# Local attention regrouped: a step of 128 tokens and eight heads becomes a unit of two heads and 512 tokens, with data moved between partitions by DMA

**Trace summary.** The page is one execution under the profiler, slowest core; times in us unless marked ns, Lnnn a source line. Parts: engine busy times, 40 slices in busy tenths (PEclk is TensorE's granted clock), DMA queues, the critical chain, the costliest instruction groups (busy, mean ns, idle before and its releaser), DMA issues.

```text
span 4754.4 us, 172350 instructions
## 1 busy us (share of the span) xinstructions
PE 4399.8 (93%) x72592; PEld 2966.4 (62%) x72592; DVE 3708.3 (78%) x5024; ACT 3033.4 (64%) x5271; POOL 2729.1 (57%) x1682
## 2 busy tenths in 40 slices
PE   4889859999889999899999899999899998899998
PEld 1444337777557777367776377775477774577773
DVE  4666458888778888678888588887688887688886
ACT  2566646666656666566666566666566666576674
POOL 2222037777357777167776277774377772577770
PEclk6899979999999999999999999999999999999999
DMA  0000000000000000000000000000000000000000
GB/s 25 2 3 3 2 29 3 3 3 3 24 7 3 3 3 3 29 3 3 3 3 11 21 3 3 3 3 25 6 3 3 3 3 24 7 3 3 3 3 18
DMA packets 9590, 36.43 MB, mean 8 GB/s; under 512 B 2048, under 2 KB 4480, under 8 KB 7936
## 3 DMA queue, kind: packets, MB, share of 16 engines
q1 hardware_dynamic: 8832, 25.29, 1.5%
HBM read 22.80 MB, written 2.10 MB: 5 GB/s over the span
## 4 chain that ended last, share of the span: by engine, by line
PE 49%; issue 17%; POOL 9%; DVE 8%; ACT 4%; POOLq 0%; DVEq 0%; ACTq 0%
PE pj_psum L1049 7%; PE s_psum L1073 6%; PE ow_psum L1113 6%; PE t_psum L1059 4%; PE ov_psum L1095 4%; PE pj_psum L1040 3%; POOL rots L913 3%; DVE qkn L1226 3%; PE s_psum L1059 3%; POOL rn L919 3%; PE pj_psum L1042 2%; PE pj_psum L1041 2%; PE t_psum L1082 2%; PE pj_psum L1161 2%; DVE den L1232 2%
## 5 line engine op out<-in xcount | busy, mean ns | idle before, releaser
L913 POOL TENSOR_TENSOR rots<-rota,rotb 128x1024 f32<-128x1024 f32 x384 | 909.8, 2369 | 877.4 <-DVE rotb L1206 877.4
L919 POOL TENSOR_TENSOR rn<-ssm,power 128x16 f32<-128x16 f32 x384 | 1127.3, 2936 | 32.0
L930 ACT ACTIVATE xn<-pj_psum 128x512 f32<-128x512 f32 x768 | 451.7, 589 | 834.3 <-PE pj_psum L1042 834.2
L1049 PE MATMUL pj_psum<-w_qkv,xs 128*64 128x256 f32 x6144 | 834.2, 393 | 6.8 <-ACT xn L930 6.8
L1049 PEld LDWEIGHTS pj_psum<-w_qkv,xs 128*64 128x64 f32 x6144 | 375.6, 137 | 254.5 <-issue 126.7
L1202 DVE TENSOR_TENSOR rota<-xn,rope 128x1024 f32<-128x1024 f32 x384 | 467.8, 1218 | 80.4 <-ACT xn L930 79.2
L1226 DVE TENSOR_TENSOR qkn<-rots,rn 128x1024 f32<-128x1024 f32 x384 | 487.1, 1268 | 19.2 <-POOL rn L919 18.7
L1232 DVE TENSOR_REDUCE den<-pe_ 128x8 f32<-128x512 f32 x384 | 263.4, 686 | 297.9 <-ACT pe_ L949 297.9
L1210 DVE TENSOR_REDUCE ss<-xn 128x16 f32<-128x1024 f32 x384 | 463.1, 1206 | 6.3 <-ACT xn L935 6.3
L1095 PEld LDWEIGHTS ov_psum<-v_t,pT 64*32 64x32 f32 x24576 | 350.1, 107 | 157.4 <-issue 156.5
L930 ACT ACTIVATE v_t<-pj_psum 128x512 f32<-128x512 f32 x768 | 433.9, 595 | 13.6 <-PE pj_psum L1049 13.6
(11 more groups left out here) (140 smaller groups left out, 8666.0 us busy)
## 6 DMA issues: line engine op xcount, KB each, us to landing
w_qkv<-in_w_qkv SPq DMA_DIRECT2D x6, 1536.0 KB, 6.5
rope<-in_win_rope SPq DMA_DIRECT2D x6, 512.0 KB, 7.4
w_o<-in_w_o SPq DMA_DIRECT2D x6, 512.0 KB, 7.6
x<-in_x_t SPq DMA_DIRECT2D x1, 2048.0 KB, 7.8
out_t<-x SPq DMA_DIRECT2D x8, 256.0 KB, 2.0
w<-in_w SPq DMA_DIRECT2D x6, 341.0 KB, 3.1
w<-in_w SPq DMA_DIRECT2D x6, 192.0 KB, 3.2
scale_bc<-in_qk_scale SPq DMA_DIRECT2D x6, 128.0 KB, 7.9
```

Of the source, the lines that this page charges most:

```text
L913: pool.tensor_tensor(flat(rots[:, k, :, :]), flat(rota[:, k, :, :]), flat(rotb[:, k, :, :]), ALU.add).then_inc(rots_ready, 1)
L919: pool.tensor_tensor(rn[:, k, :], ssm[:, :], power[:, :], ALU.pow).then_inc(rn_ready, 1)
L930: act.activation(dst, pj_psum[:, q % 2, :], ACT.Copy).then_inc(proj_read, 1)
L1049: ins = nc.tensor.matmul(pj_psum[64 * par:64 * par + 64, q % 2, to:to + 256], xs[:, at:at + 64], cols, start=True, stop=True)
```

**Old kernel.**

- time, median of 3: 4762.54 us (4759.64 to 4767.74)
- the profiled execution: 4756.43 us, span in the trace 4754.4 us
- PE busy: 4399.8 us (93%)
- DVE busy: 3708.3 us (78%)
- ACT busy: 3033.4 us (64%)
- POOL busy: 2729.1 us (57%)
- DMA queue q1, share of 16 engines' span: 1.5%
- 1400 to 1500 us (attention): PE busy, granted clock: 98.71 us, 1.00
- same stretch: DVE, ACT, POOL busy: 87.25, 67.46, 75.32 us

**Computes.**

```python
# DIM = 128, HEADS = 16, DIM_HEAD = 64, INNER = 1024, WINDOW = 32, QK_SCALE = 8.0; x: [8, 512, 128]
def shift_tokens(t):                      # second half of the features comes from the token before
    a, s = jnp.split(t, 2, -1)
    s = jnp.pad(s, ((0, 0), (1, 0), (0, 0)))[:, :-1]
    return jnp.concatenate([a, s], -1)

def attn_layer(x, Wqkv, qs, ksc, Wo):
    q, k, v = jnp.split(x @ Wqkv, 3, -1)  # each to [b, 16, n, 64]
    q = l2norm(q) * qs
    k = l2norm(k) * ksc
    cos, sin = jnp.cos(freqs), jnp.sin(freqs)
    q = q * cos * scale + rotate_half(q) * sin * scale
    k = k * cos * inv + rotate_half(k) * sin * inv
    out = local_attention(q, k, v)        # 32 queries see their own and the previous 32 keys, softmax
    return out.transpose(0, 2, 1, 3).reshape(b, n, INNER) @ Wo

for i in range(6):
    x = attn_layer(shift_tokens(x), ...) + x
    x = ffn_layer(shift_tokens(x), ...) + x
```

**Change tried.** The unit is now a pair of heads over the 512 tokens of one sequence: 8 units per sequence, 64 per layer, 384 in all, as many as there were steps. Queries and keys are projected with their features on the partitions (128 features of two heads x 512 tokens), so their transposes go. In this layout the swap of the rotary halves runs across partitions: SyncE (SP) issues four DMAs from one on-chip tile to another per unit. The sums of squares are taken by matmuls with ones; the inverse root is a Ln, an Exp and a Square on ScalarE (ACT) and one Newton step on DVE. It lies on eight rows and is spread over 64 partitions each by eight DMAs per unit. The values are projected in three fp32r matmuls per unit, and one or two DMAs write a copy shifted by 32 tokens. The output projection is one matmul of 512 columns. Each unit's stages are spread over six rounds. The next layer's attention weights are loaded and split as soon as the last unit's keys are normalised, and the residual of stage A goes to DRAM and is read back at the end. The core of the diff:

```diff
+        stage = sb(part, "stage", [128, 3 * INNER])
+        w_hi = sb(part, "w_hi", [128, 3 * INNER], F32R)
+        w_lo = sb(part, "w_lo", [128, 3 * INNER], F32R)
...
+        swapped = sb(part, "swapped", [128, 2, 2, S])
+        z = sb(part, "z", [128, 2, 2, S])
+        qk_t = sb(part, "qk_t", [128, 2, 2, WIN + S])
...
+        rnb = stage[:, 0:4 * S].rearrange("p (k q t) -> p k q t", k=2, q=2)
+        log_ss, root, root_sq, newton_u = (stage[:, 4 * S + 256 * i:4 * S + 256 * i + 256] for i in range(4))
...
+        PAIRS = HEADS // 2
+        U = B * PAIRS
+        LAG = 5
...
+                def swap_halves(l, n):
+                    k = n % 2
+                    sp.wait_ge(raw_ready, l * U + n + 1)
+                    if n >= 2:
+                        sp.wait_ge(zq_ready, l * U + n - 1)
+                        sp.wait_ge(zk_ready, l * U + n - 1)
+                    for a in range(4):
+                        to, at = 32 * a, 32 * (a ^ 1)
+                        sp.dma_start(swapped[to:to + 32, k, :, :], raw[at:at + 32, k, :, :]).then_inc(swap_in[k], 16)
+
+                def spread_norms(l, n):
+                    k = n % 2
+                    sp.wait_ge(rnx_ready, l * U + n + 1)
+                    if n >= 2:
+                        sp.wait_ge(qk_ready, l * U + n)
+                    for t in range(4):
+                        q, half = t // 2, t % 2
+                        for h in range(2):
+                            row = 32 * t + 16 * h
+                            sp.dma_start(rnb[64 * h:64 * h + 64, k, q, 256 * half:256 * half + 256],
+                                         rnx[row:row + 1, k, :].unsqueeze(1).broadcast_to([1, 64, 256])).then_inc(rnb_in[k], 16)
+
+                def shift_values(l, g):
+                    hf, j = g // 4 % 2, g % 4
+                    sp.wait_ge(v_read, l * U + g + 1)
+                    sp.dma_start(v_sh[32:128, hf, j, :, :], v_in[0:96, hf, j, :, :]).then_inc(vb_in[hf], 16)
+                    if j:
+                        sp.dma_start(v_sh[0:32, hf, j, :, :], v_in[96:128, hf, j - 1, :, :]).then_inc(vb_in[hf], 16)
...
+                    sp.wait_ge(qk_ready, l * U + 1)
+                    sp.dma_start(stage[:, :], wqkv[l, :, :]).then_inc(w_in, 16)
...
+                    for s in range(U + LAG):
+                        if s == 0:
+                            shift_values(l, 0)
+                        if in_layer(s):
+                            swap_halves(l, s)
+                        if in_layer(s - 1):
+                            spread_norms(l, s - 1)
+                        if in_layer(s + 1):
+                            shift_values(l, s + 1)
...
+                def other_part(l, n):
+                    k = n % 2
+                    if n % PAIRS == 3 and n < U - PAIRS:
+                        pool.wait_ge(xs_parts_ready, (l * B + n // PAIRS + 1) * 2 + 2)
+                    elif n == 0:
+                        pool.wait_ge(xs_parts_ready, l * B * 2 + 2)
+                    pool.wait_ge(swap_in[k], (l * (U // 2) + n // 2 + 1) * SWAP_IN)
+                    for q in range(2):
+                        x = swapped[:, k, q, :]
+                        pool.tensor_tensor(x, x, rope[:, q, 1, :], ALU.mult).then_inc(other_ready, 1)
+
+                def add_queries(l, n):
+                    k = n % 2
+                    pool.wait_ge(own_ready, l * U + n + 1)
+                    pool.wait_ge(other_ready, (l * U + n) * 2 + 1)
+                    pool.tensor_tensor(z[:, k, 0, :], z[:, k, 0, :], swapped[:, k, 0, :], ALU.add).then_inc(zq_ready, 1)
...
+                def root_of(l, n, part_of):
+                    if part_of == 0:
+                        act.wait_ge(ss_done, l * U + n + 1)
+                        act.activation(log_ss.rearrange("p (k t) -> p k t", k=2), ss_psum, ACT.Ln,
+                                       scale=ROOT_SCALE * ROOT_SCALE).then_inc(log_ready, 1)
+                    elif part_of == 1:
+                        act.wait_ge(log_ready, l * U + n + 1)
+                        if n:
+                            act.wait_ge(rnx_ready, l * U + n)
+                        act.activation(root, log_ss, ACT.Exp, scale=-0.5).then_inc(root_ready, 1)
                     else:
...
+                        act.wait_ge(root_ready, l * U + n + 1)
+                        act.activation(root_sq, root, ACT.Square, scale=ROOT_SCALE).then_inc(root_sq_ready, 1)
...
+                def project(l, n):
+                    b, hp = n // PAIRS, n % PAIRS
+                    k = b % 2
+                    if n:
+                        pe.wait_ge(own_ready, l * U + n)
                     for q in range(2):
...
+                        col = q * INNER + 128 * hp
+                        hi, lo = (w[:, col:col + 128] for w in (w_hi, w_lo))
+                        nc.tensor.matmul(qk_psum[:, q, :], hi, xs_hi[:, k, :], start=True, stop=False)
+                        nc.tensor.matmul(qk_psum[:, q, :], hi, xs_lo[:, k, :], start=False, stop=False)
+                        ins = nc.tensor.matmul(qk_psum[:, q, :], lo, xs_hi[:, k, :], start=False, stop=True)
+                    ins.then_inc(qk_done, 1)
...
+                def project_values(l, g):
...
+                    nc.tensor.matmul(t_psum[:, :], hi, w_hi[:, col:col + HALF * WD], start=True, stop=False)
+                    nc.tensor.matmul(t_psum[:, :], hi, w_lo[:, col:col + HALF * WD], start=False, stop=False)
+                    nc.tensor.matmul(t_psum[:, :], lo, w_hi[:, col:col + HALF * WD], start=False, stop=True).then_inc(v_done, 1)
...
+                def sum_squares(l, n):
+                    pe.wait_ge(sq_ready, l * U + n + 1)
+                    if n >= 3:
+                        pe.wait_ge(o_ready, l * U + n - 2)
+                    elif n:
+                        pe.wait_ge(u_ready, l * U + n)
+                    for bank in range(2):
+                        for t in range(4):
+                            at = 256 * (t % 2) + 128 * bank
+                            ins = nc.tensor.matmul(ov_psum[32 * t:32 * t + 32, bank, 384:S], head_ones[:, :],
+                                                   sq[:, t // 2, at:at + 128], start=True, stop=True)
+                    ins.then_inc(ss_done, 1)
...
+                    o = oT[:, n % 2, :, :].rearrange("p (x jj) (c t) -> p (jj c) x t", x=2, c=2)
+                    ins = nc.tensor.matmul(ow_psum[:, :], w_o[:, hp, :], o, start=hp == 0, stop=hp == PAIRS - 1)
...
+                def own_part(l, n):
+                    dve.wait_ge(raw_ready, l * U + n + 1)
+                    if n >= 2:
+                        dve.wait_ge(qk_ready, l * U + n)
+                    alone(dve)
+                    dve.tensor_tensor(z[:, n % 2, :, :], qk_psum[:, :, :], rope[:, :, 0, :], ALU.mult).then_inc(own_ready, 1)
+
+                def add_keys(l, n):
+                    k = n % 2
+                    dve.wait_ge(own_ready, l * U + n + 1)
+                    dve.wait_ge(other_ready, (l * U + n) * 2 + 2)
+                    dve.tensor_tensor(z[:, k, 1, :], z[:, k, 1, :], swapped[:, k, 1, :], ALU.add).then_inc(zk_ready, 1)
+
+                def newton(l, n):
+                    dve.wait_ge(root_sq_ready, l * U + n + 1)
+                    dve.tensor_tensor(newton_u.rearrange("p (k t) -> p k t", k=2), root_sq.rearrange("p (k t) -> p k t", k=2),
+                                      ss_psum, ALU.mult).then_inc(u_ready, 1)
+                    dve.wait_ge(u_ready, l * U + n + 1)
+                    dve.scalar_tensor_tensor(rnx[:, n % 2, :], newton_u, 3.0, root, ALU.subtract, ALU.mult).then_inc(rnx_ready, 1)
+
+                def normalise_qk(l, n):
+                    k = n % 2
+                    dve.wait_ge(zq_ready, l * U + n + 1)
+                    dve.wait_ge(zk_ready, l * U + n + 1)
+                    dve.wait_ge(rnb_in[k], (l * (U // 2) + n // 2 + 1) * RNB_IN)
+                    if n >= 2:
+                        dve.wait_ge(s_done, l * U + n - 1)
+                    alone(dve)
+                    dve.scalar_tensor_tensor(qk_t[:, k, :, WIN:WIN + S], rnb[:, k, :, :], RN_CLAMP, z[:, k, :, :],
+                                             ALU.max, ALU.mult).then_inc(qk_ready, 1)
+
+                def subtract_max(l, n):
+                    s = s_psum[:, :, 0:256].rearrange("p r (c d) -> p r c d", d=2 * WIN)
+                    m = mx[:, :].rearrange("p (r c) -> p r c", r=2)
+                    dve.wait_ge(s_done, l * U + n + 1)
+                    dve.tensor_reduce(m, s, AX.X, ALU.max).then_inc(mx_ready, 1)
+                    dve.wait_ge(mx_ready, l * U + n + 1)
+                    dve.tensor_tensor(pr[:, :, :].rearrange("p (r c) d -> p r c d", r=2), s,
+                                      m.unsqueeze(3).broadcast_to([128, 2, 4, 2 * WIN]), ALU.subtract).then_inc(sub_ready, 1)
+
...
+                    for s in range(U + LAG):
+                        if in_layer(s - 4):
```

(253 more changed lines are left out.)

425 lines of the change are left out of this document (136 added, 289 removed).

**Effect.** The kernel now needs 59.6% more time.

The changed kernel takes 7596.07 us (7592.36 to 7606.72, four runs) against 4761.09 us for the kernel before: a ratio of 1.596, 95% interval 1.5929 to 1.5991. The direction was forecast; the time lies far above the range.

A forecast was written before the change was run, and what follows sets the result against it. The prediction took DVE's serial loop through the spreading DMAs as the bound: 4.2 + 5.7 = 9.9 us, 1.2 more than before, times 384 +460 us; +115 allowance, -90 weight loading, on 4,762: 5,250 us, range 4,800 to 5,800.

The forecast's parts named there:

- The direction: Whole kernel: slower than before, chance 0.83; faster 0.15, within 0.2% 0.02.
- a loop through the Newton step, the spreading DMAs and normalise_qk: DVE's fixed order around the spreading DMAs: said to set the period at 9.9 us, 1.2 more than before.
- DVE's part of the loop: Normalising 1.27 us, own_part 1.22, add_keys half that, two quarter-width operations of 0.35, handoffs some 0.4: 4.2 us.
- I had 0.35: Time allowed in DVE's part for two quarter-width operations of the Newton step.
- SyncE issues eight DMAs in 3.7 us and the last lands 2.0 us later: Spreading in the loop: one issue per 0.46 us, eight take 3.7, last landing about 2.0 behind: 5.7 us.
- The broadcasts that read one partition 64 times, the shared queue and the clock: Allowance for the spreading, the queue shared with swaps and TensorE's clock in waits: 0.3 us a unit, +115 us.
- Earlier weight loading: At five layer borders, earlier loading and splitting of weights gives back 15 to 20 us each, -90 us.
- TensorE needs 7.3 us a unit: TensorE's work per unit after the change, ones-matmuls included: about 7.3 us; other engines need less.
- if the DMAs were quick: Case of eight DMAs issued and landed within about 3 us: TensorE bounds, about 4,170 us; faster had chance 0.15.
- the 1.5 and 1.2 us said to be saved: On TensorE per step: value projection shrinks from 2.2 to some 0.7 us; query and key transposes, about 1.2, go.
- The base: Attention period of the kernel before: 8.7 us a step, from 23 steps in 200 us.

**Why the direction was right and the size wrong.**

The main cause: each unit's inverse norms were spread over the partitions by eight DMAs in the middle of DVE's serial loop, and each of them read a single partition 64 times. One turn of the loop took 16.0 us, 11.2 of them for these DMAs, where a step had taken 8.87. Without the spreading, all else in place, the kernel took 4337.2 us, against 7596.1 with it and 4761 before. Of these 3,259 us, 1,639 went when each DMA read 16 partitions, another 780 when four DMAs of 32 partitions did the work of eight, and the last 840 with the round trip itself.

- *The period is set by a loop through the Newton step, the spreading DMAs and normalise_qk, not by TensorE.* Right. Letting DVE go on without the spread norms, with every DMA still issued and the next weights loaded a few rounds later, brought the period from 16.0 to 12.3 us; taking the swaps and shifts out and leaving the loop alone gained 212 us only.
- *DVE's part of the loop is 4.2 us.* Nearly right: 4.6 us measured. The operation that ends the Newton step takes 1.06 us in a turn of the changed kernel (at 1528.88 us) while GpSimd executes and 0.44 in the run with four DMAs where GpSimd is idle; I had 0.35.
- *SyncE issues eight DMAs in 3.7 us and the last lands 2.0 us later: 5.7 us.* This term is the step that failed: it measured 11.2 us, 6.15 from the first issue to the start of the last and 5.04 until that one had landed. This is 5.5 us more, which over 378 distances (63 in each of six layers) is 2,080 us. The 2.0 us came from stores of 256 KB that read all 128 partitions, and 0.46 us per issue from loads into an empty queue. Those stores themselves, at the end of the trace before, started 0.87 us apart (eight from 4745.8 to 4751.9), though each issue took 0.34: a dearer distance that was there to be read. Here the source is one partition, at 54 to 57 GB/s for the DMAs in flight together; the landing takes 4.7 us in the median, and the later issues stretch from 0.6 to 1.0 - 1.3 us. With the same eight DMAs reading 16 partitions each, the landing was 2.34 us and the kernel took 5956.9 us; with four DMAs reading 32 partitions each, 5176.8 us.
- *The broadcasts that read one partition 64 times, the shared queue and the clock cost 0.3 us a unit.* The right suspect with a price more than ten times too small: the sources alone were worth 4.3 us a unit (1,639 / 384). It was put in as an allowance, though no row of the trace before read one partition many times, so nothing bounded it from above, and the range should have been open on that side.
- *Earlier weight loading gives back 90 us.* Wrong in sign as a sum: the stretch between two layers' attention grew from 123.1 to 147.7 us, 123 us in all. It was 131.1 us without the spreading, at a period of 7.53, 138.3 with four DMAs at 9.70, and 140.4 with 16 sources at 11.72: it grows with the period, as filling and draining a pipeline of six rounds would. But at 7.53 it was already 8 us longer than before. What the earlier load is worth by itself was not tried.
- *TensorE needs 7.3 us a unit, the other engines less, and if the DMAs were quick the kernel would take about 4,170 us.* Near in size: 7.53 us a unit and 4337.2 us with the spreading left out. Luck has a part in it: 8.7 less the 1.5 and 1.2 us said to be saved is 6.0, and the ones-matmuls took 0.65 us a unit there, so the terms do not add up to 7.3. And DVE does not need less: from 1000 to 1100 us TensorE is busy 95.9 us and DVE 95.3, with normalise_qk at 1.84 us on average, against 1.23 in the changed kernel, and add_keys at 1.26 against 0.84. Which of the two sets the 7.53 us was not tried. What was meant to be gained is there, 1.3 us a unit, and lies hidden under the wait.
- *The base.* I read 8.7 us a step before; the first layer shows 8.87.

The Trainium skill, "SBUF — State Buffer", section "Door 1: The DMA port swizzle", says that on-chip memory has 16 DMA ports of eight partitions each, that partitions 0 and 32 share one while 64 lies on another, and gives 27.6 GB/s measured through one port with transfers of 1 MiB. By its table the eight source partitions (0, 16, 32 and so on to 112) lie on four ports, the first four on two of them and the last four on the other two. Two ports would give some 55 GB/s and four some 110, estimates by that page. Where only the spreading ran, the trace has 54 GB/s over ten us and 61 from 1005 to 1013 us, but 103 in one microsecond of these. The averages lie near the lower estimate, the peak near the upper one: the trace does not contradict the figure, and shows no steady limit of two ports. No run here separates one partition from the port it belongs to, nor the number of partitions from the number of times that each is read.

**What to carry to other kernels.**

Price a DMA inside a kernel by its source's partitions as well as by its bytes: here 64 KB broadcast from one partition took 4.7 us to land, from 16 partitions 2.3, and the issues behind it took longer too. If a value already lies in many equal rows, as it did here behind the ones-matmuls, let the broadcast read them all. And before putting a DMA between two stages of an in-order engine, add up issue gaps, landing and the engine's own work around the loop; the swaps and shifts here, which are awaited a round or so later, cost 212 us of 7,596 together.

**What the runs showed of the hardware that I had not expected.**

- 64 KB from one partition to 64 took 4.7 us to land, with or without other DMAs in the queue; eight of them moved 54 GB/s while the DMA engines showed 69% busy, and a weight load before moved 416 GB/s at about 90%. The busy share of the DMA engines says little of their rate.
- SyncE's issue of a DMA isn't a constant: 0.33 to 0.69 us for the loads before, a median of 0.61 us for these on-chip copies, 0.46 to 1.90 over the kernel. Behind the spreading, the four swaps took some 3.7 us to issue; with 16 sources they took 2.4 in most rounds.
- The DVE operation of 256 columns that ends the Newton step, with both inputs in on-chip memory (L1333), took 1.04 us started at 1528.88, while a GpSimd multiplication ran from 1528.10 (two of them took 2.97 us, so the first some 1.49, an estimate), and 0.42 us with GpSimd idle. The Trainium skill, "SBUF — State Buffer", section "SBUF: two separate sides", says that such a DVE operation and a GpSimd operation that reads on-chip memory exclude each other for a whole instruction. The trace agrees: GpSimd's first operation ended at about 1529.6, and 0.42 us from there would be the end at 1529.9 to 1530.0.
